# Routing weights repeated by DMA, and two products per expert tile split between GpSimd and VectorE

## The edit

After the router, the routing weights of a chunk are transposed to 16 rows in fp32 and stored to scratch memory in DRAM (`cw_rows`). In the last stage a DMA per tile reads two of these rows and repeats each on 64 partitions, into one of eight buffers `cwb`. GpSimd multiplies SiLU of the gate by it (`sc`), and VectorE multiplies the result by the up projection. The matmul that spread the weights, its 0/1 matrix, and the split of the weights into three bf16 parts are gone; the PSUM bank that this frees becomes a third bank for the up projection. GpSimd's own low parts are now those of tiles 3 and 8.

```diff
@@ -725,8 +724,8 @@
         lg = sb("lg", [P, TC, E2])
         pr0, pr1 = sb("pr0", [P, TC, E2 + 6]), sb("pr1", [P, TC, E2 + 6])
         mx8 = sb("mx8b", [P, TC, 8])
-        cw, cwr = sb("cw", [P, TC, E2]), sb("cwr", [P, TC, E2])
-        cw3 = sb("cw3", [P, TC, 3, E2], BF16)
+        cw = sb("cw", [P, TC, E2])
+        cwT = sb("cwT", [E2, CW])
...
-            for pair in range((NCH - 2) // 2):
-                sp.wait_ge(masked, E1 * (2 * pair + 1))
-                load(2 * pair + 2, 0)
-                sp.wait_ge(masked, E1 * (2 * pair + 2))
-                load(2 * pair + 3, 1)
+            for c in range(NCH + 1):
+                if c + 2 < NCH:
+                    sp.wait_ge(masked, E1 * (c + 1))
+                    load(c + 2, c % 2)
+                if c >= 1:
+                    b, n = GATED.at(c, "F cT")
+                    sp.wait_ge(emptied[b], n)
+                    sp.dma_start(k.cw_rows[:, c - 1], cwT[:]).then_inc(cw_stored, 16)
+            sp.wait_ge(cw_stored, 16 * NCH)
...
@@ -869,9 +871,7 @@
                     elif name == "F cT":
                         pe.wait_ge(routed, c)
                         for t in range(TC):
-                            last = pe.matmul(bank[0:3 * E2, P * t:P * t + P],
-                                             cw3[:, t].rearrange("p a e -> p (a e)"), identb[:],
-                                             start=True, stop=True)
+                            last = pe.transpose(bank[0:E2, P * t:P * t + P], cw[:, t], ident[:])
                     last.then_inc(filled[b], 1)
...
                     if u == 15 and finish:
                         bank, done = copied("F cT")
-                        act.copy(CWT[0:3 * E2, bass.ds((c - 1) * CW, CW)], bank[0:3 * E2]).then_inc(done, 1)
+                        wait(act, cw_stored, 16 * (c - 1))
+                        act.copy(cwT[:], bank[0:E2]).then_inc(done, 1)
...
@@ -1080,15 +1076,10 @@
                             own.add(dve.match_replace(pr1[:, t], mx8[:, t], pr0[:, t], -BIG))
                     elif at == (13, 2):
                         own.settle()
-                        own.add(stt(cw[:], pr1[:, :, 0:E2], -BIG, pr0[:, :, 0:E2], ALU.is_le, ALU.mult))
-                        own.settle()
-                        own.add(dve.tensor_copy(cw3[:, :, 0], cw[:]))
-                    elif at == (14, 0):
-                        own.settle()
-                        own.add(tt(cw3[:, :, 1], cw[:], cw3[:, :, 0], ALU.subtract))
-                        own.add(tt(cwr[:], cw[:], cw3[:, :, 0], ALU.subtract))
-                        own.settle()
-                        tt(cw3[:, :, 2], cwr[:], cw3[:, :, 1], ALU.subtract).then_inc(routed, 1)
+                        if c >= 2:
+                            b, n = GATED.at(c - 1, "F cT")
+                            dve.wait_ge(emptied[b], n)
+                        stt(cw[:], pr1[:, :, 0:E2], -BIG, pr0[:, :, 0:E2], ALU.is_le, ALU.mult).then_inc(routed, 1)
...
@@ -1111,7 +1102,8 @@
 PIECE2 = 3
 LAG2 = 3
 RING2 = 6
-POOL2 = (1, 4, 7)
+POOL2 = (3, 8)
+WEIGHTS2 = 8
...
         for name in ("gate", "up", "down"):
             parts[name] = (sb(f"W{name}h", [P, U2, P], F32R), sb(f"W{name}l", [P, U2, P], F32R))
-        pick = sb("pick3", [P, U2 - 1, 2, F2], BF16)
-        sg, tu, hg = sb("sg", [P, 2, CW]), sb("tu", [P, 2, CW]), sb("hg3", [P, 3, CW])
+        cwb = sb("cwb", [P, WEIGHTS2, CW])
+        sc = sb("sc", [P, 2, CW])
+        sg, hg = sb("sg", [P, 2, CW]), sb("hg3", [P, 3, CW])
...
-        psu = [ps(f"psup{i}", [P, 512]) for i in range(2)]
-        psc = ps("psweight", [P, 512])
+        psu = [ps(f"psup{i}", [P, 512]) for i in range(3)]
         psO = [ps(f"psdown{i}", [P, 512]) for i in range(2)]
...
             def body(c, par, scores, finish):
+                if scores:
+                    for j in range(U2 - 1):
+                        g = (U2 - 1) * c + j
+                        wait(sp, weighed, g - WEIGHTS2 + 1)
+                        src = k.cw_rows[2 * j:2 * j + 2, c].rearrange("e (a n) -> e a n", a=1)
+                        sp.dma_start(cwb[:, g % WEIGHTS2], src.to_broadcast([2, F2, CW])
+                                     ).then_inc(weights_in[g % WEIGHTS2], 16)
                 if finish:
                     prv = 1 - par
                     sp.wait_ge(x3_made, c)
...
             def body(c, par, scores, finish):
                 for j in range(U2):
+                    if scores and j < U2 - 1:
+                        g = (U2 - 1) * c + j
+                        pool.wait_ge(weights_in[g % WEIGHTS2], 16 * (g // WEIGHTS2 + 1))
+                        pool.wait_ge(silu_made, U2 * c + j + 1)
+                        if j >= 2:
+                            wait(pool, gated, U2 * c + j - 1)
+                        else:
+                            wait(pool, gated, U2 * (c - 1) + j + 7)
+                        pool.tensor_tensor(sc[:, g % 2], sg[:, (par + j) % 2], cwb[:, g % WEIGHTS2], ALU.mult
+                                           ).then_inc(weighed, 1)
                     if scores and j in POOL2:
                         n = ring(par, j)
                         wait(pool, added, U2 * c + j - RING2 + 1)
...
             def body(c, par, scores, finish):
@@ -1256,13 +1256,8 @@
                     chunk = bass.ds(c * CW, CW)
                     wait(pe, silu_made, g - 1)
                     three(psg[b][:], "gate", j, XTh[:, chunk], XTl[:, chunk], True, True)
-                    wait(pe, gated, g - 1)
-                    three(psu[b][:], "up", j, XTh[:, chunk], XTl[:, chunk], True, True).then_inc(gate_up, 1)
-
-                def spread(j):
-                    wait(pe, gated, U2 * c + j)
-                    pe.matmul(psc[:], pick[:, j].rearrange("p a f -> p (a f)"), CWT[:, bass.ds(c * CW, CW)],
-                              start=True, stop=True).then_inc(weight, 1)
+                    wait(pe, gated, g - 2)
+                    three(psu[j % 3][:], "up", j, XTh[:, chunk], XTl[:, chunk], True, True).then_inc(gate_up, 1)
...
                     if (scores and j >= LAG2) or (j < LAG2 and finish):
                         add(j)
-                    if scores and j < U2 - 1:
-                        spread(j)
                     if j == LAG2 + 1 and finish:
                         pe.wait_ge(oT_kept, c)
...
                 prv = 1 - par
 
                 def weigh(j):
-                    g, b, n = U2 * c + j, (par + j) % 2, j % 3
-                    dve.wait_ge(silu_made, g + 1)
+                    g, n = U2 * c + j, j % 3
                     if j >= 3:
                         low_done(dve, c, j - 3)
                     else:
                         low_done(dve, c - 1, j - 3 + U2)
                     if j == U2 - 1:
-                        tt(hg[:, n], sg[:, b], psu[b][:], ALU.mult).then_inc(gated, 1)
+                        dve.wait_ge(silu_made, g + 1)
+                        weighted = sg[:, (par + j) % 2]
                     else:
-                        own.add(tt(tu[:, b], sg[:, b], psu[b][:], ALU.mult))
-                        own.settle()
-                        dve.wait_ge(weight, (U2 - 1) * c + j + 1)
-                        tt(hg[:, n], tu[:, b], psc[:], ALU.mult).then_inc(gated, 1)
+                        dve.wait_ge(weighed, (U2 - 1) * c + j + 1)
+                        weighted = sc[:, ((U2 - 1) * c + j) % 2]
+                    tt(hg[:, n], weighted, psu[j % 3][:], ALU.mult).then_inc(gated, 1)
 
                 def low(j):
...
 def setup(nc, ctx):
     k = Kept()
     k.X = ctx.enter_context(nc.sbuf_tensor("X", [P, NCH * TC, D], F32))
+    k.cw_rows = nc.dram_tensor("cw_rows", (E2, NCH, CW), F32, kind="Internal").ap()
```

More of the change, by code:

```diff
@@ L700, in sem @@
             return ctx.enter_context(nc.semaphore(name))
-        X, XTh, XTl, ident, CWT = k.X, k.XTh, k.XTl, k.ident, k.CWT
+        X, XTh, XTl, ident = k.X, k.XTh, k.XTl, k.ident
         Wih, Wil = sb("Wih", [P, U1, P], F32R), sb("Wil", [P, U1, P], F32R)
@@ L705, in gated_experts @@
         Wr = sb("Wr", [P, E2])
-        identb = sb("identb", [P, P], BF16)
         ones = sb("ones", [P, P], F32R)
@@ L739, in gated_experts @@
         w_lo = sem("weights_low_made")
-        consts, spread_consts = sem("constants_made2"), sem("wide_constants_made")
+        consts, cw_stored = sem("constants_made2"), sem("choices_stored")
         own_v, own_p = sem("vector_results2"), sem("pool_results2")
@@ L840, in _ @@
             pe.wait_ge(consts, 2)
-            pe.wait_ge(spread_consts, 2)
             pe.wait_ge(loaded, 16)
@@ L919, in _ @@
                 act.copy((Wih, Woh)[w][:, PIECE * i:PIECE * (i + 1)], stage[:, n % 4]).then_inc(w_hi, 1)
-            act.wait_ge(spread_consts, 2)
             def body(c, par, scores, prepare, finish):
@@ L981, in _ @@
             tt, ts, stt = dve.tensor_tensor, dve.tensor_scalar, dve.scalar_tensor_tensor
-            dve.memset(CWT[:], 0.0).then_inc(spread_consts, 1)
```

(15 more changed lines are left out.)

## What the kernel has to compute

```python
def _L0_ffn_ref(x, Wr, Wg, Wu, Wd, Sg, Su, Sd):      # T = 8192 tokens, D = 128, E = 16, K = 2, F = 64
    xf = x.reshape(T, d)
    shared = jax.nn.silu(xf @ Sg) * (xf @ Su) @ Sd
    probs = jax.nn.softmax(xf @ Wr, axis=-1)
    topk_p, topk_i = jax.lax.top_k(probs, K)
    cw = jnp.zeros((T, n_exp), x.dtype).at[jnp.arange(T)[:, None], topk_i].add(topk_p)

    def step(acc, ew):
        wg, wu, wd, c = ew
        y = jax.nn.silu(xf @ wg) * (xf @ wu) @ wd
        return (acc + y * c[:, None], None)
    routed, _ = jax.lax.scan(step, jnp.zeros_like(xf), (Wg, Wu, Wd, cw.T))
    return (routed + shared).reshape(b, s, d)
...
x = _layernorm(x + _L0_ffn_ref(x, ...), axis=-1)
```

## The kernel as it stood

| what | value |
|---|---|
| time, median of 3 runs (lowest to highest) | 1462.24 us (1461.79 to 1462.49) |
| the profiled execution: its own time, its span | 1465.24 us, 1463.4 us |
| TensorE busy over the span | 1255.9 us (86%) |
| VectorE | 1118.1 us (76%) |
| ScalarE | 842.4 us (58%) |
| GpSimd | 509.0 us (35%) |
| mean granted TensorE clock | 0.934 |
| start of the last stage's first projection | 1110.67 us |
| the four ScalarE operations that make a chunk's outputs | 1.65 us together |

### Profiler output for the unedited kernel

How to read it: one execution, slowest core, us unless ns; L and a number is a source line. 1 busy time by engine, 2 the same in 40 slices (tenths; PEclk the granted TensorE clock), 3 DMA queues, 4 the chain that set the end, 5 groups by cost and what they waited for, 6 DMA issues and landing times. The chain is left out here.

```text
span 1463.4 us, 27314 instructions
## 1 busy us (share of the span) xinstructions
PE 1255.9 (86%) x9815; PEld 911.6 (62%) x9842; DVE 1118.1 (76%) x2739; ACT 842.4 (58%) x1619; POOL 509.0 (35%) x458
## 2 busy tenths in 40 slices
PE   5888888888888837888898888888866999999996
PEld 2555666666666625666666666666644777777774
DVE  1688777877778737887888888888856888878885
ACT  3677777767777425545555545555544555555554
POOL 3011111111111124766667666567542222222222
PEclk9999999999999657999999999999987999999998
DMA  1000000000000011000000000000001000000001
GB/s 31 10 9 9 9 17 9 9 9 9 16 10 2 2 41 60 15 15 15 15 15 15 19 21 20 15 15 15 1 0 49 8 15 15 8 15 15 15 8 22
DMA packets 55222, 22.75 MB, mean 16 GB/s; under 512 B 35888, under 2 KB 54064, under 8 KB 55088
## 3 DMA queue, kind: packets, MB, share of 16 engines
q1 hardware_dynamic: 55088, 21.01, 5.9%
HBM read 16.80 MB, written 4.19 MB: 14 GB/s over the span
## 5 line engine op out<-in xcount | busy, mean ns | idle before, releaser
L820 POOL TENSOR_TENSOR hl<-hg,hh 128x512 fp32r<-128x512 f32 x176 | 248.0, 1416 | 188.3 <-ACT hh L935 151.0
L935 ACT CAST hh<-hg 128x512 fp32r<-128x512 f32 x256 | 158.6, 620 | 221.4 <-DVE hg L1010 221.3
L1010 DVE SCALAR_TENSOR_TENSOR hg<-psH,gs 128x512 f32<-128x512 f32 x256 | 171.0, 684 | 58.9 <-PE psH L883 56.5
L1302 ACT ACTIVATE sg<-psgate 128x512 f32<-128x512 f32 x144 | 85.8, 596 | 146.1 <-PE psup L1252 146.1
L1353 DVE TENSOR_TENSOR tu<-sg,psup 128x512 f32<-128x512 f32 x128 | 87.9, 686 | 63.7 <-ACT sg L1302 63.7
L1029 DVE SCALAR_TENSOR_TENSOR wm<-ids,whl 128x512 fp32r<-128x512 int32 x128 | 136.4, 1067 | 0.0
L1228 POOL TENSOR_TENSOR hl<-hg,hh 128x512 fp32r<-128x512 f32 x48 | 62.0, 1293 | 202.7 <-ACT hh L1309 202.7
L272 POOL TENSOR_TENSOR rstd<-vare,minus_half 128x4 f32<-128x4 f32 x16 | 16.3, 1018 | 334.2 <-DVE vare L645 334.2
L881 PE MATMUL psH<-XTh,Wih 128*128 128x512 f32 x256 | 114.4, 447 | 20.1 <-DVE hg L1010 19.3
L406 PE MATMUL psP<-ident,PR 128*128 128x128 f32 x512 | 93.1, 310 | 42.6 <-ACT PR L504 42.6
L420 PEld LDWEIGHTS psO<-VB,PT 128*64 128x64 f32 x2048 | 77.3, 142 | 58.7 <-ACT PT L498 30.1
(11 more groups left out here) (215 smaller groups left out, 3250.4 us busy)
## 6 DMA issues: line engine op xcount, KB each, us to landing
xin<-in_x SPq DMA_DIRECT2D x32, 128.0 KB, 2.8
wts<-in_ctx SPq DMA_DIRECT2D x32, 128.0 KB, 3.0
ids<-in_itok_BxS2xS SPq DMA_DIRECT2D x32, 128.0 KB, 3.1
out<-x3s SPq DMA_DIRECT2D x32, 128.0 KB, 2.4
hg<-in_w_in SPq DMA_DIRECT2D x4, 256.0 KB, 4.2
hg<-in_w_out SPq DMA_DIRECT2D x4, 256.0 KB, 4.2
hg<-in_w_up SPq DMA_DIRECT2D x2, 192.0 KB, 3.0
hg<-in_w_down SPq DMA_DIRECT2D x2, 192.0 KB, 3.3
```

What stands on the lines that cost most here:

```text
L820: pool.tensor_tensor(hl[:, u % 4], hg[:, u % 4], hh[:, u % 4].bitcast(F32), ALU.subtract).then_inc(lo_made["gpsimd"], 1)
L935: act.copy(hh[:, u % 4], hg[:, u % 4]).then_inc(hi_made, 1)
L1010: stt(hg[:, u % 4], psH[u % 2][:], 0.0, gs[:, u // 2 % 2], ALU.max, ALU.mult).then_inc(gated, 1)
```

## On the chip

Run time went up by 30.7%.

| what | before | after |
|---|---|---|
| time, median (lowest to highest) | 1462.02 us (1461.79 to 1462.49) | 1911.39 us (1909.91 to 1912.89) |
| ratio, 95% interval | | 1.307 (1.305 to 1.310) |
| the profiled execution's span | 1463.4 us | 1909.0 us |
| mean granted TensorE clock | 0.934 | 0.847 |
| first projection of the last stage | 1110.67 us | 1114.33 us |

The kernel is 449 us slower, and all but 4 us of that lie in the last stage. First the page after: engine totals, the granted clock by slice, the shares of the chain that ended last, two groups, and the loads of the routing weights.

What follows compares the result with a forecast made beforehand. TensorE was taken to set the pace. Stalls of 3.3 us plus 1 to 4 us, less 1.84 us saved per chunk, lose 37 to 82 us in 15 chunks; the router gives back a few: 1515 us, range 1465 to 1550.

Steps and rivals of the forecast that it cites:

- GpSimd's throughput suffices: Last stage: eight GpSimd products per chunk, about 1.29 us each, add 10 us in a chunk of some 19 us, which fits.
- 1 to 4 us more: Per chunk: late ScalarE outputs delay tile 8's low part, the next chunk's weights behind output stores, and its first product.
- GpSimd's order: Last stage, tile 6: deviation and shift sit between tile 6's and 7's products and await VectorE; TensorE stalls 3.3 us.
- the chain: Tile 6, up projection's end to low part: SiLU, GpSimd, VectorE and statistics, 8.9 us against 5.5 us of TensorE matmuls.
- 2.5 to 5.5 net: Last stage: loss per chunk in us after subtracting the 1.84 us saved; 15 chunks lose 37 to 82 us.
- 1.84 us of matmuls: Last stage: eight wide matmuls of about 0.230 us leave each chunk on TensorE, 29 us in 16 chunks.
- The router stage: Before the last stage: four small VectorE operations fewer per chunk, giving back a few us.
- the way to the other side: Queues overlap better than the hand count, TensorE stays full, 29 us come through: 1433 us; faster by over 0.2%: chance 0.13.

## Afterwards

### Why the prediction was wrong

The forecast was 1515 us (1465 to 1550), slower; the kernel took 1911 us. The direction was right, the size was not.

**The main cause.** Each load that repeats two rows of routing weights over 2 x 64 partitions takes 5.2 us, and a chunk needs eight, 41.7 us, where the whole chunk took 21.1 us before; with the turn of the chunk it now takes 49.6. With the same bytes moved by transfers of 64 partitions, two per tile, the kernel took 1610 in place of 1911 us: 302 of the 449 us that the change lost. Issued ahead of the output stores besides, they left it at 1535 us. That a repeated row is slow to read is excluded: 64 different rows in the old shape left it at 1925 us. The DMA share of 0.14 of 16 engines, in the changed kernel and with 64 different rows alike, is 2.2 engines; the profile does not number the engines, so that there are two is read from the share and from what the shape changes. The Trainium skill has a rule for it: "DMA: Bandwidth & Descriptors", section "Rules for kernel authors", has an outermost dimension of c < 16 confine a transfer to at most c engines, and names a leading broadcast of c copies as an example. Here c is 2, the two rows, and the share of 2.2 engines agrees. By the roughly 27 GiB/s per engine in the section "Specifications" of that page of the Trainium skill, a load on two engines is estimated at 4.5 us; 5.2 us were measured.

**The step that failed.** The prediction checked that GpSimd's throughput suffices (eight products of 1.29 us) and went on as if the data were there; loads stood in its sum only as a delay at the turn of the chunk, within "1 to 4 us more". It had no term for the rate of the loads, and that rate, one load in 5.2 us, set the pace of the stage. The trace before held none of that shape, but the operand in the diff, two rows repeated 64 times, was there to be asked about.

**What held: GpSimd's order.** The prediction said that reciprocal deviation and shift at tile 6 would hold up tile 7's product, so that TensorE waits 3.3 us for tile 6's low part. With the weights loaded for the first chunk only, and so without loads in the others, the wait was 3.08 us, and moving the two operations behind tile 7's product took 36 us off the time (1560 to 1524 us). That the size fits so well is partly luck. The prediction gave the chain 8.9 us from the end of tile 6's up projection, and TensorE 24 matmuls meanwhile. In that run the chain took about 9.9 us, and 27 matmuls lie in between (6.2 us at the 0.230 us of the prediction), which with 8.9 us would have left 2.7. In the changed kernel itself the wait hid under the loads: in one chunk tile 7's product started 5.45 us behind tile 6's, where the beat of the loads is 5.2 us.

**The turn of the chunk: right in kind, too small.** The next chunk's weights were said to come late behind the output stores, and that with ScalarE's late outputs was put at 1 to 4 us a chunk. With fast transfers, issuing the loads ahead of the stores took the kernel from 1610 to 1535 us, 30.4 to 25.5 us a chunk: 4.9 us for the place of the loads alone. So the term was too small: with fast transfers still behind the stores a chunk lost 9.3 us against the kernel before (30.4 less 21.1), where the forecast had 2.5 to 5.5 net, and 1610 us too lies above the range. The loss of the kernel with early loads, 4.4 us a chunk (25.5 less 21.1), falls into the foretold span, but its loads no longer come late; that is no confirmation.

**What failed besides.** TensorE lost 1.84 us of matmuls per chunk, but it no longer sets the pace (busy for 175 of 300 us in the last stage, where it was full before), so that saved nothing. The router stage, said to give back a few us, gave nothing: the last stage's first projection began at 1114.33 in place of 1110.67 us. Part of that shows in the trace: SyncE issued the stage's first load of expert weights at 1105.07 us, 1.94 us after it issued the last store of routing weights, whose end the changed kernel awaits there. What makes the rest is not shown. And the way to the other side, in which the queues overlap, TensorE stays full and the kernel takes 1433 us, was far off: even with fast, early loads the kernel is 5% slower than before.

### What to carry to other kernels

A DMA share that looks small is a mean over 16 engines: multiply it by 16, and if that is near a small whole number (here 2.1 to 2.2), look at the outermost dimension of the transfer. Put the partitions outermost, and issue a load ahead of anything in its queue that waits for the compute's end. When work moves to an idle engine, its own list must be read in order: whatever waits there for a late result now holds up the new work behind it.

### What the runs showed of the hardware

GpSimd's and VectorE's work lengthen each other. GpSimd's product took 1269 ns in the changed kernel, where VectorE is mostly idle, and 1393 ns with early loads. The loads are not what lengthens it, for with the weights loaded for the first chunk only it took 1390 ns. With transfers of 64 partitions VectorE's subtraction of two SBUF tiles, 0.68 us when GpSimd is idle, took 1.61 us beside GpSimd's products, from the two timelines:

```profile
1323.21 1.27 POOL L1224 TENSOR_TENSOR sc<-sg,cwb 128x512 f32<-128x512 f32 x1 [0.50 <-ACT sg L1296]
1323.41 1.61 DVE L1357 TENSOR_TENSOR hl<-hg,hh 128x512 fp32r<-128x512 f32 x1
1324.78 1.39 POOL L1224 TENSOR_TENSOR sc<-sg,cwb 128x512 f32<-128x512 f32 x1 [0.30 <-ACT sg L1296]
1324.94 0.67 DVE L1349 TENSOR_TENSOR hg<-sc,psup 128x512 f32<-128x512 f32 x1
...
1327.23 0.68 DVE L1357 TENSOR_TENSOR hl<-hg,hh 128x512 fp32r<-128x512 f32 x1
```

The product with one operand in PSUM (`hg`) kept its time, 0.67 us inside a GpSimd product. The Trainium skill, "SBUF — State Buffer", section "Who interferes with whom", states that a VectorE instruction with two SBUF inputs contends with a GpSimd instruction that reads SBUF, and that one with at most one such input, outside the modes that use two ports, does not; these durations agree.

TensorE's clock fell with its idle time: 0.74 granted in 1200 to 1500 us of the changed kernel, 1.00 in 1120 to 1400 us before. Behind a wait of 4.17 us (its down projection at 1514.33 us) its wide matmuls started 0.43 us apart, the lower level of 1.2 GHz, and later in the same chunk 0.23 us apart, that of 2.4 GHz. What this cost here was not priced.
